# A graph network: attention's window sums carried on by PE and stored from ACT's queue, and the edge MLP with two steps between its layers

## The diff under test

In the edge MLP the second layer follows the first by two steps in place of one, and the third the second by two; the hidden values of layers 1 and 2 alternate between two PSUM tiles each, and the DMA queue of the stores follows three steps later. In attention the sums of a window are carried into the next one: PE adds to each window a matmul of the sums before it with a shifted unit matrix, which DVE makes by comparing a row of numbers with each partition's place less the step of the base. A window's rows then hold all that was added to them so far, ACT's queue stores them with a plain DMA, and POOL's accumulating DMA is gone. Five small DVE instructions ahead of the loop prepare the steps.

```diff
-        ps_hidden = [ps_t[n][:, 0:2 * P] for n in range(2)]
+        ps_first = [ps_t[n][:, 0:2 * P] for n in range(2)]
+        ps_second = [ps_q[n][:, 0:2 * P] for n in range(2)]
...
-            straight_pipeline(groups, [(0, load_radial), (3, store_parts)])
+            straight_pipeline(groups, [(0, load_radial), (6, store_parts)])
...
-                act.activation(h1[:, g % 2, :], ps_hidden[0], ACT.Silu, scale=float(RB) ** -0.5).then_inc(h1_ready, 1)
+                act.activation(h1[:, g % 2, :], ps_first[g % 2], ACT.Silu, scale=float(RB) ** -0.5).then_inc(h1_ready, 1)
...
-            straight_pipeline(groups, [(2, silu3), (1, silu2), (0, silu1)])
+            straight_pipeline(groups, [(4, silu3), (2, silu2), (0, silu1)])
...
-                after(pe, h1_ready, g)
-                pe.matmul(ps_hidden[0], w["mlp1"][:, :], radial[:, g % 4, :], start=True, stop=True).then_inc(hidden1, 1)
+                after(pe, h1_ready, g - 1)
+                pe.matmul(ps_first[g % 2], w["mlp1"][:, :], radial[:, g % 4, :], start=True, stop=True).then_inc(hidden1, 1)
...
-            straight_pipeline(groups, [(2, layer3), (1, layer2), (0, layer1)])
+            straight_pipeline(groups, [(4, layer3), (2, layer2), (0, layer1)])
...
-            def add_window(k):
-                if k % 2 == 0:
-                    return
-                v = k // 2
-                pool.wait_ge(sums_ready, v + 1)
-                after(pool, scattered[0], 16 * v)
-                first_node = pool.value_load(w["src_base"][0:1, v:v + 1], min_val=0, max_val=w["last_base"])
-                pool.dma_start(dram["att_sum"][0][bass.ds(first_node, P), :], window_sums[:, v % 2, :],
-                               accum_op=ALU.add).then_inc(scattered[0], 16)
-
             if windowed:
-                straight_pipeline(blocks, [(1, gather_sorted), (5, add_window)])
-                pool.wait_ge(scattered[0], 16 * blocks // 2)
+                straight_pipeline(blocks, [(1, gather_sorted)])
...
+            def shift_sums(k):
+                v = k // 2
+                if k % 2 == 0 or v == 0:
+                    return
+                after(dve, summed, k - 3)
+                dve.tensor_scalar(shifted[:, v % 2, :], w["iota_f"][:, :], step[:, v:v + 1], None,
+                                  ALU.is_equal).then_inc(shift_to_ready, 1)
...
+            def store_window(k):
+                if k % 2 == 0:
+                    return
+                v = k // 2
+                act.wait_ge(sums_ready, v + 1)
+                after(act, scattered[0], 16 * v)
+                first_node = act.value_load(w["src_base"][0:1, v:v + 1], min_val=0, max_val=w["last_base"])
+                act.dma_start(dram["att_sum"][0][bass.ds(first_node, P), :], window_sums[:, v % 2, :]).then_inc(scattered[0], 16)
...
-                                  (6, on_tile, normalise), (0, on_tile, load_part)])
+                                  (6, on_tile, normalise), (5, on_block, store_window), (0, on_tile, load_part)])
...
+                carried = k % 2 == 1 and v > 0
                 for u in range(t):
                     last = pe.matmul(ps_window, near[:, k % 6, u, :], m[:, k % 2, u, :],
-                                     start=(k % 2 == 0 and u == 0), stop=(k % 2 == 1 and u == t - 1))
+                                     start=(k % 2 == 0 and u == 0), stop=(k % 2 == 1 and u == t - 1 and not carried))
+                if carried:
+                    pe.wait_ge(shift_to_ready, v)
+                    last = pe.matmul(ps_window, shifted[:, v % 2, :], window_sums[:, (v - 1) % 2, :], start=False, stop=True)
                 last.then_inc(summed, 1)
```

More of the change, by code:

```diff
@@ L612, in silu2 @@
                 after(act, hidden3, g - 1)
-                act.activation(h2[:, g % 2, :], ps_hidden[1], ACT.Silu,
+                act.activation(h2[:, g % 2, :], ps_second[g % 2], ACT.Silu,
                                scale=SILU_2MOM * float(HID) ** -0.5).then_inc(h2_ready, 1)
@@ L707, in layer1 @@
                 pe.wait_ge(radial_in[g % 4], 16 * (g // 4 + 1))
-                after(pe, h1_ready, g)
-                pe.matmul(ps_hidden[0], w["mlp1"][:, :], radial[:, g % 4, :], start=True, stop=True).then_inc(hidden1, 1)
+                after(pe, h1_ready, g - 1)
+                pe.matmul(ps_first[g % 2], w["mlp1"][:, :], radial[:, g % 4, :], start=True, stop=True).then_inc(hidden1, 1)
             def layer2(g):
                 pe.wait_ge(h1_ready, g + 1)
-                after(pe, h2_ready, g)
-                pe.matmul(ps_hidden[1], w["mlp2"][:, :], h1[:, g % 2, :], start=True, stop=True).then_inc(hidden2, 1)
+                after(pe, h2_ready, g - 1)
+                pe.matmul(ps_second[g % 2], w["mlp2"][:, :], h1[:, g % 2, :], start=True, stop=True).then_inc(hidden2, 1)
             def layer3(g):
@@ L794, in build_attention @@
         ones = s.sb("ones", [2, P], F32R)
-        bias_hi = s.sb("bias_hi", [2, D], F32R)
         bias = s.sb("bias", [2, D], F32R)
+        shifted = s.sb("shifted", [P, 2, P])
+        step = s.sb("step", [P, tiles // W])
+        own_place = s.sb("own_place", [P, 1])
         minus_base = s.sb("minus_base", [P, tiles // W])
@@ L799, in build_attention @@
         s_out = s.sb("s_out", [P, D])
+        bias_hi = s_out[0:2, :].bitcast(F32R)
         q_window = s.sb("q_window", [P, 3, 2 * HD])
@@ L819, in build_attention @@
         wf_in, ones_ready, minus_ready, weight_ready = (s.sem(n) for n in ("wf_in", "ones_ready", "minus_ready", "weight_ready"))
+        step_ready, shift_to_ready = s.sem("step_ready"), s.sem("shift_to_ready")
         (empty_ready, den_ready, rden_ready, a_ready, a_turned, aT_ready, multiplied1, r1T_ready,
@@ L1040, in vector_program @@
             if windowed:
+                dve.tensor_tensor(shifted[:, 0, :], w["ident"][:, :], w["iota_f"][:, :], ALU.mult).then_inc(step_ready, 1)
+                dve.tensor_tensor(step[:, 1:], w["src_base"][:, 1:], w["src_base"][:, 0:tiles // W - 1],
+                                  ALU.subtract).then_inc(step_ready, 1)
+                dve.wait_ge(step_ready, 1)
+                dve.tensor_reduce(own_place[:, :], shifted[:, 0, :], AX.X, ALU.add).then_inc(step_ready, 1)
+                dve.wait_ge(step_ready, 3)
+                dve.tensor_scalar(step[:, 1:], step[:, 1:], -1.0, own_place[:, 0:1], ALU.mult, ALU.add).then_inc(step_ready, 1)
+                dve.wait_ge(step_ready, 4)
                 dve.tensor_scalar(ones[:, :], w["ident"][0:2, :], 0.0, 1.0, ALU.mult, ALU.add).then_inc(ones_ready, 1)
@@ L1048, in vector_program @@
                 timetable(steps, [(6, on_tile, scales), (3, on_block, score_edges), (0, on_block, find_near),
-                                  (5, on_tile, add_residual), (1, on_tile, normalise_sums), (3, on_block, weigh_values)])
+                                  (5, on_tile, add_residual), (1, on_tile, normalise_sums), (3, on_block, weigh_values),
+                                  (3, on_block, shift_sums)])
             else:
```

## What the kernel has to compute

```python
# attention
att = jnp.exp(jnp.einsum('ehd,ehd->eh', Q[receivers], K[senders]) / sqrt(DK))
denom = jax.ops.segment_sum(att, receivers, num_segments=N)
att = att / denom[receivers]
msg = att[:, :, None] * V[senders]
agg = jnp.zeros((N, HEADS, DV), dtype=V.dtype).at[receivers].add(msg)
...
# edge MLP, the first three of four layers
h = edge_feats
for W in (W_mlp1, W_mlp2, W_mlp3):
    h = SILU_2MOM * jax.nn.silu(h @ W / jnp.sqrt(jnp.float32(W.shape[0])))
```

## Baseline

| what | before |
|---|---|
| median of three runs | 3997.44 us (3995.76 to 4002.63) |
| profiled execution, own time | 4033.86 us |
| its span | 4032.2 us |
| PE busy, share of the span | 3535.8 us, 88% |
| DVE | 2974.6 us, 74% |
| POOL | 2584.8 us, 64% |
| ACT | 1636.9 us, 41% |
| mean granted TensorE clock | 0.962 |

### Profiler output for the unedited kernel

The page is one execution under the profiler, slowest core; times in us unless marked ns, Lnnn a source line. Parts: engine busy times, 40 slices in busy tenths (PEclk is TensorE's granted clock), DMA queues, the critical chain, the costliest instruction groups (busy, mean ns, idle before and its releaser), DMA issues. The chain is left out here.

```text
span 4032.2 us, 78641 instructions
## 1 busy us (share of the span) xinstructions
PE 3535.8 (88%) x21830; PEld 2942.5 (73%) x21942; DVE 2974.6 (74%) x7216; ACT 1636.9 (41%) x3650; POOL 2584.8 (64%) x2597
## 2 busy tenths in 40 slices
PE   8669877777768998988899859999999999999977
PEld 7437664444446777777777739999999999999966
DVE  8787652222237888888888839999999999999953
ACT  0002226666643445544554523333333333333347
POOL 0777777777727777777777716666666666666620
PEclk7799999999989999999999979999999999999989
DMA  1109983333348888888888837888888888888868
GB/s 48 44 2 308 279 225 93 94 100 101 101 144 235 232 236 238 239 238 231 234 237 237 233 99 213 217 219 219 214 220 218 217 216 220 217 216 218 221 184 287
DMA packets 387472, 780.44 MB, mean 194 GB/s; under 512 B 109010, under 2 KB 167570, under 8 KB 386948
## 3 DMA queue, kind: packets, MB, share of 16 engines
q0 software_dynamic: 182784, 485.87, 45.8%
q1 hardware_dynamic: 188388, 269.05, 22.1%
q10 hardware_dynamic: 15904, 20.63, 1.5%
HBM read 550.52 MB, written 224.77 MB: 192 GB/s over the span
## 5 line engine op out<-in xcount | busy, mean ns | idle before, releaser
L1600 POOL DMA_INDIRECT ms_node<-s_tab,ms_lane_send x784 | 802.0, 1023 | 598.2 <-DVE ms_prods L1727 477.9
L649 POOL DMA_INDIRECT record<-w_record,w_spot x784 | 768.5, 980 | 339.4 <-issue 237.8
L914 POOL DMA_INDIRECT at_rows<-kv_tab,at_record x784 | 782.5, 998 | 302.3 <-issue 279.8
L1843 PEld LDWEIGHTS ms_ps_m<-ms_near_y,ms_prods 128*128 128x128 f32 x6272 | 795.9, 191 | 45.4 <-issue 0.2
L1843 PE MATMUL ms_ps_m<-ms_near_y,ms_prods 128*128 128x96 f32 x6272 | 814.6, 273 | 0.0
L1759 ACT ACTIVATE ms_dot<-ms_node,ms_lane_y 128x128 f32<-128x128 f32 x784 | 313.5, 400 | 946.8 <-DVE ms_dot L1705 915.6
L1722 DVE TENSOR_TENSOR ms_prods<-ms_ps_w,ms_node 128x384 f32<-128x384 f32 x784 | 429.6, 548 | 0.0
L1192 PE MATMUL at_ps_b<-at_m,at_near 128*128 128x264 f32 x1568 | 403.4, 399 | 0.8 <-DVE at_m L1002 0.8
L1720 DVE TENSOR_TENSOR ms_prods<-ms_ps_w,ms_node 128x256 f32<-128x256 f32 x784 | 329.3, 420 | 68.4 <-PE ms_ps_m L1843 66.3
L1822 PE MATMUL ms_ps_w<-w_mlp_hi,ms_h_parts 128*128 128x512 f32 x784 | 344.4, 439 | 24.4 <-DMA ms_h_parts<-parts 23.9
L1192 PEld LDWEIGHTS at_ps_b<-at_m,at_near 128*128 128x128 f32 x1568 | 294.1, 199 | 43.2 <-DVE at_m L1002 1.2
(11 more groups left out here) (200 smaller groups left out, 7228.0 us busy)
## 6 DMA issues: line engine op xcount, KB each, us to landing
msg_sum<-ms_sums POOLq DMA_DIRECT2D x112, 512.0 KB
ms_h_parts<-parts SPq DMA_DIRECT2D x196, 256.0 KB
at_q_window<-q_split SPq DMA_DIRECT2D x112, 256.0 KB, 4.4
msg_sum<-w_zeros SPq DMA_DIRECT2D x50, 512.0 KB
ou_tot<-msg_sum SPq DMA_DIRECT2D x50, 512.0 KB, 5.2
parts<-pj_hT_hi SPq DMA_DIRECT2D x98, 256.0 KB, 2.2
parts<-pj_hT_lo SPq DMA_DIRECT2D x98, 256.0 KB, 2.2
att_sum<-at_window_sums POOLq DMA_DIRECT2D x112, 132.0 KB
```

The source lines that it names most:

```text
L649: pool.indirect_dma_start(dram["record"], bass.IndirectOffsetOnAxis(ap=w["spot"][:, t:t + 1], axis=0), w["record"][:, t, :], None).then_in ...
L914: pool.indirect_dma_start(rows[:, k % 4, u, :], None, dram["kv_tab"], bass.IndirectOffsetOnAxis(ap=record[:, k % 4, u, 1:2], axis=0)).then ...
L1600: pool.indirect_dma_start(node[:, n, :, :].rearrange("p m c -> p (m c)"), None, dram["s_tab"], bass.IndirectOffsetOnAxis(ap=lane_send[:, k ...
L1843: return pe.matmul(ps_m[b][:, bass.ds(offset + first, PAD + SPAN)], prods[:, k % 4, product, :], places, start=False, stop=(k % W == W - 1 ...
```

## On the chip

Slower: a run takes 0.64% more time than it did.

The kernel with the change takes 4027.28 us (median of five runs, 4015.21 to 4034.81) where the kernel before takes 3997.44 us: the medians differ by 30 us. The ratio over the runs is 1.0064, 95% interval 1.0043 to 1.0084, which is 17 to 34 us: slower, by under one per cent.

A forecast was written before the change was run, and what follows sets the result against it. The prediction took PE and ACT's loop, then POOL's scatter, to bound the first stage, and POOL, then PE, attention. Gains of 50 + 57 = 107 us, less 2 us, gave 3997 - 105 = 3892 us, range 3855 to 3938 us.

The forecast's parts named there:

- 57 us from attention: Attention: window falls from 10.3 to 9.8 us, times 112 windows, as POOL's gain is half spent on PE.
- less 2 us: Start of attention: the added start work was put at 2 us, taken off the gain of 107 us.
- POOL is the limit: Attention: POOL never waits long and sets the 10.3 us window, gathers 9.18 us plus accumulating DMA 1.14 us, the latter removed.
- the next limit is PE, so 9.8 us: Attention without POOL's DMA: PE's busy 9.3 us per window plus two carried-product passes of about 0.26 us each.
- the strongest way to a slower kernel: Attention: ACT's register load and store delay exponentials, carried matmul lengthens PE's chain; 11 us window costs 78 us; slower: 0.02.
- about 50 us: Edge MLP's end: barrier moves forward only this much, from DVE's last result at 1168 us towards POOL's last DMA at 1112.74.
- 1.86 us: Edge MLP: ACT's time per group once its 0.95 us wait goes; 196 groups need some 365 us, not 551 us.

## Review

### Why the prediction was wrong

Main cause: attention's part makes the kernel slower by 55 us, and the edge MLP's part gives back only 26 us of it. On one chip the kernel before took 4000.43 us, with the new lags in the MLP alone 3974.59 us, with the store moved to ACT's queue as well 3991.95 us, and with the carried product and its comparison too, the whole change, 4029.38 us. The forecast was 3892 us: 50 us from the MLP, 57 us from attention, less 2 us. Most of the miss, 112 us, lies in attention: POOL's DMA, whose removal was to pay, cost next to nothing where it stood, and what replaced it lengthened the work of the engines that set the pace.

Who waited for whom in attention, in the kernel before, 1250 to 2250 us (us in total, times, longest us):

```profile
PE at_ps_q L1181 <- DVE at_m L1002: 48.6, 50, 2.7
PE at_ps_b L1171 <- ACT at_near_t L1085: 46.7, 46, 3.3
...
DVE at_rows L991 <- DMA at_rows<-kv_tab,at_record: 1.9, 2, 1.0
```

- **The step "POOL is the limit" in attention failed.** It rested on POOL having no long gaps: seven gathers of 9.18 us and a DMA of 1.14 us fill the window of 10.3 us. But an engine without long gaps is the limit only if others wait for what it brings. In the kernel before DVE waited 1.9 us in 1000 us for gathered rows (the last line above). With the MLP's new lags in both kernels, leaving out POOL's DMA and putting nothing in its place took the time from 3984.39 to 3978.18 us; the gathers in 900 us stayed at 615, and POOL waited 139.7 us for DVE instead. Relief worth 57 us by the prediction was worth some 6 us, hardly clear of the spread of the runs.

  The Trainium skill says, in "Perfetto Trace Analysis", section "DMA Optimizations", that balancing DMAs across the engines that can issue them may help if descriptor generation is the bottleneck. Here the condition did not hold, as the 6 us show. The Trainium skill's "DMA: Bandwidth & Descriptors", section "SWDGE vs HWDGE vs iDMA", says that a DMA that accumulates can come from GpSimd only, which would be why the sums had to be carried by PE once ACT stored them; no run here tried another engine.

- **The step "the next limit is PE, so 9.8 us" had about the right addend and the wrong base.** Two passes at 0.26 us were forecast, and PE's busy time per window rose by 0.49 us (9.36 to 9.85 us) when the carried product and its comparison were added to the store. But PE was already part of the loop that set the window: it was busy 9.3 of 10.3 us, and the other 1.0 us went on waits for DVE to finish weighing and for ACT's turned matrix (the first two lines above). The prediction dropped that idle time, as if POOL had caused it. Nearly all of it stayed: 1.05 us without, 0.97 us with the product and its comparison. The window grew by 0.41 us in steady attention, 37 us over the kernel.

  Those 37 us are not PE's alone. With the store and the comparison but no product the kernel took 4004.87 us, with the store and the product but the comparison in the first windows only 4025.81 us, that is 20.5 and 41.4 us over the MLP's new lags alone on the same chip. Set against the 17.4 and 54.8 us of the other chip, the product costs 24 to 34 us and DVE's comparison (0.28 us each) 3 to 13 us, the larger figures where the other is present. These differences are between two chips and good to some microseconds.

- **ACT's store had no term in the sum, and it cost 17 us** (3974.59 to 3991.95 us with the store alone). How it does so is not shown. The prediction named it, together with the carried matmul, as the strongest way to a slower kernel, at a chance of 0.02: 78 us for both, a window of 11 us, an end at 4025 us. Both together cost 54.8 us, at a window of 10.8 us. That 4025 us came near the 4027.28 us measured is luck: both attention's loss there and the MLP's gain were some 24 us too large, and the two errors cancel.

- **The MLP's gain of "about 50 us" was mis-sized for the times it was taken from: 26 us.** The mechanism was right. A group fell from 2.81 to 2.11 us (not 1.86 us: PE, busy 399 of the 400 us from 600 to 1000 us, sets it now, not ACT), and the stage then ends with POOL's scatter, issued last at 1114.89 us. Between the traces before and after, attention's start did move by 49.6 us. But the trace before was of an execution of 4033.86 us, and the gain was taken off a median of 3997.44 us. In that execution the MLP began at 601.9 us and its last DVE result came at 1168 us, 566 us later. No trace shows the kernel before at 3997 to 4000 us, but four traces of kernels with the new lags come from runs beside it at that level. In them the MLP began at 577 to 579 us; an MLP of 566 us from there would end 29 to 35 us after the issue of POOL's last DMA in the same trace (an estimate from these rows), and 26 us were measured. On the other chip the MLP began at 611 to 617 us in four traces, which by the same estimate puts its end 60 to 65 us after POOL's last DMA; 62 us were measured. So the part's worth goes with the distance from the MLP's end to POOL's, and it moves with the start of the MLP.

The parts add up: 4000.43 - 25.84 + 17.36 + 37.43 = 4029.38 us.

### What to carry to other kernels

Before work is taken off an engine that seems to have no gaps, look at the other side: who waits for its results, and for how long. If nobody does, its full row only says that it keeps pace. Work moved from it onto the engines of the loop that sets the pace then lengthens that loop: here the carried product added 42 to 52 us to PE's busy time and 26 to 32 us to attention, although PE idled some 130 us there. A saving that ends at a barrier is worth the distance to the next engine to arrive there, and that distance must come from an execution that took as long as the time it is taken from.

### What the runs showed of the hardware that was not expected

The same code ahead of the MLP reached it some 35 us apart: its first matmul came at 577 to 579 us in three traces of one chip, and in the trace of the kernel after, whose chip is not on record; it came at 611 to 617 us in four traces of another chip. The trace of the kernel before, whose chip is not on record either, lies between at 601.9 us. In the work ahead of it, from 300 to 600 us, the DMA engines moved 275 to 277 GB/s at a busy share of 0.89 to 0.91 in the traces of the early starts, and 264 to 267 GB/s at 0.99 to 1.02 in those of the late ones. Why is not shown. POOL's scatter, at one DMA per 1.27 us near its end, differed little: its last issue came at 1110 to 1119 us in all nine traces. A kernel whose stage ends with the scatter hides most of the difference (3974.59 and 3984.39 us with the MLP's new lags alone); the kernel before shows it in full (4000.43 and 4046.09 us).
